# Attention with an error-mixing stage on eight cores: another order for the start of the mixing stage

**Profile.** The page is one execution under the profiler, slowest core; times in us unless marked ns, Lnnn a source line. Parts: engine busy times, 40 slices in busy tenths (PEclk is TensorE's granted clock), DMA queues, the critical chain, the costliest instruction groups (busy, mean ns, idle before and its releaser), DMA issues.

```text
span 521.2 us, 11011 instructions; the slowest of 8 cores (516.6 to 521.2 us)
## 1 busy us (share of the span) xinstructions
PE 484.2 (93%) x4108; PEld 195.1 (37%) x4108; DVE 424.0 (81%) x1159; ACT 332.1 (64%) x423; POOL 81.6 (16%) x133
## 2 busy tenths in 40 slices
PE   3999887989999999999999999999999999998996
PEld 1466543334333332323232322213213224336885
DVE  3877599899999999999999999999999951105773
ACT  2364424455476777888878787877886888980000
POOL 1734006361202000210000000000101001110322
PEclk9899898999999999999999999999999999997999
DMA  7568724620044000009050000003001004100001
GB/s 195 190 166 154 186 82 61 103 92 23 21 62 82 22 2 22 22 2 122 2 163 0 2 2 2 1 1 97 28 2 42 0 11 141 34 1 2 12 33 42
DMA packets 28647, 29.02 MB, mean 56 GB/s; under 512 B 3729, under 2 KB 27538, under 8 KB 28594
## 3 DMA queue, kind: packets, MB, share of 16 engines
q1 hardware_dynamic: 24770, 22.42, 18.5%
q10 hardware_dynamic: 2704, 2.62, 2.1%
q0 software_dynamic: 1120, 3.28, 2.1%
HBM read 17.44 MB, written 10.75 MB: 54 GB/s over the span
## 4 chain that ended last, share of the span: by engine, by line
PE 53%; DVE 31%; issue 8%; ACT 5%; DMA 1%; SPq 0%; DVEq 0%; POOLq 0%; POOL 0%; ACTq 0%
DVE pmax L2105 19%; PE acc L1820 14%; PE slot L1751 10%; DVE sums L2100 7%; PE pbank L521 6%; PE score L1782 6%; ACT prob L2029 3%; PE pbank L454 2%; DVE sums L2094 2%; PE score L1022 2%; PE score L1831 2%; DMA x_all<-x_in 1%; PE acc L1046 1%; DVE pmax L2100 1%; PE slot L993 1%
## 5 line engine op out<-in xcount | busy, mean ns | idle before, releaser
L2029 ACT ACTIVATE prob<-score 128x1024 f32<-128x1024 f32 (+3 forms) x320 | 269.6, 896 | 66.9 <-PE score L1782 32.5
L2105 DVE TENSOR_REDUCE pmax<-slot 128x1 f32<-128x512 f32 x336 | 210.5, 682 | 3.0 <-PE slot L1751 2.3
L1751 PE MATMUL slot<-kst,qst 64*128 64x512 f16 (+3 forms) x616 | 168.8, 351 | 12.2 <-DVE pmax L2100 6.1
L1820 PE MATMUL acc<-prob,val 128*17 128x512 f32 (+3 forms) x1280 | 149.0, 537 | 0.2 <-ACT yt L2014 0.2
L1782 PE MATMUL score<-qst,kst 64*128 64x512 f16 (+3 forms) x640 | 137.3, 353 | 2.1 <-ACT prob L2029 1.4
L2100 DVE CUSTOM_DVE_ANT_0 sums<-slot,mask_qk 128x256 bf16<-128x256 f32 (+3 forms) x256 | 111.8, 485 | 6.4 <-PE slot L1751 4.4
L1751 PEld LDWEIGHTS slot<-kst,qst 64*128 64x128 f16 x616 | 45.4, 94 | 163.9 <-DVE pmax L2105 102.1
L1782 PEld LDWEIGHTS score<-qst,kst 64*128 64x128 f16 x640 | 36.3, 94 | 46.6 <-ACT prob L2029 36.5
L1789 PE MATMUL score<-mask_kq,pick 64*128 64x64 f16 x512 | 38.7, 192 | 0.0
L1820 PEld LDWEIGHTS acc<-prob,val 128*17 128x17 f32 x1280 | 21.6, 95 | 37.9 <-issue 32.4
L1789 PEld LDWEIGHTS score<-mask_kq,pick 64*128 64x128 f16 x512 | 30.8, 96 | 9.3 <-issue 0.9
(11 more groups left out here) (176 smaller groups left out, 434.1 us busy)
## 6 DMA issues: line engine op xcount, KB each, us to landing
qst<-q_scratch SPq DMA_DIRECT2D x24, 128.0 KB, 5.8
kst<-k_scratch SPq DMA_DIRECT2D x18, 128.0 KB, 5.0
xn_scratch<-xn SPq DMA_DIRECT2D x4, 512.0 KB, 8.7
q_scratch<-part SPq DMA_DIRECT2D x8, 256.0 KB, 3.5
k_scratch<-part SPq DMA_DIRECT2D x8, 256.0 KB, 4.0
y_scratch<-yt POOLq DMA_DIRECT2D x8, 256.0 KB, 2.4
x_all<-x_in SPq DMA_DIRECT2D x3, 512.0 KB, 7.8
earlier<-y_scratch SPq DMA_DIRECT2D x3, 512.0 KB, 4.6
```

The lines of the kernel that those rows point to most:

```text
L1751: last = nc.tensor.matmul(slot[w % SLOTS][:, at:at + wd], qst[c % BUFS][rows_of(h), column(n, h), P * i:P * (i + 1)], kst[seg][rows_of(h), ...
L1820: last = nc.tensor.matmul(acc[PAD * h:PAD * h + VW, cut(c, j):CH], val[:, j, VW * (QH * n + h):VW * (QH * n + h + 1)], p[:, h % 2, 0:wd], ...
L2029: nc.scalar.activation(prob[(2 * b + half) % (2 * PROBS)][:, :, 0:wd], score[r % 2][:, :, 0:wd], ACT.Exp, scale=by).then_inc(exp_done, 1)
L2105: last = nc.vector.tensor_reduce(dst, src, AX.X, ALU.max)
```

**Old kernel.**

| what | value |
|---|---|
| median of 3 runs | 521.69 us (520.4 to 522.25) |
| profiled execution, its own time | 522.96 us |
| its span, slowest core (7) | 521.2 us |
| spans of the 8 cores | 516.6 to 521.2 us |
| busy on core 7: TensorE / VectorE / ScalarE / GpSimd | 484.2 / 424.0 / 332.1 / 81.6 us |
| mean granted TensorE clock, core 7 | 0.977 |

**Reference program.**

```
xn = layernorm(x)                                   # x: (4, 2048, 256), 16 heads of 16
q, k = heads(split(xn @ W_attn)); v = heads(xn)
y  = softmax(causal(q k^T * scale)) v
e  = v[1:] - y[:-1]                                 # error of each row
qa = -leaky_relu(-q[1:] * scale); ka = sigmoid(0.02 * heads(xn[:-1] @ W_k2) * scale)
w  = tril(qa ka^T)                                  # linear, no softmax
y2 = concat(0, w e)
out = x + merge(y) @ W_proj + merge(y2) @ W_proj + ffn(xn)
```

**Change tried.** The early units get eight bank entries of their own: units 3 and 4 use slot1 and slot2, unit 5 uses slot0 after unit 0's mask, units 6 and 7 use the banks of units 1 and 3. The rounds become units 0 to 2, 3 to 5, 6 and 7. VectorE runs `early_keep` first, then one mask, the division, and the other masks. TensorE runs tile 0's state products ahead of round 1, turns tile 1 ahead of round 2, and runs tile 0's `apply` after round 2. For later tiles the turning stays between `apply` and `update`.

```diff
-    ROUND = 3
-    UNITS = EARLY_TILES * NQ
+    ROUNDS = (range(0, 3), range(3, 6), range(6, 8))
+    MASKED_BEFORE = (0, 1, 4)
...
     def inner_bank(k, a):
-        return early_abank[(NQ * k + a) % ROUND] if k < EARLY_TILES else abank[a]
+        return early_abank[NQ * k + a] if k < EARLY_TILES else abank[a]
...
     def early_inner(pe, x):
-        units = [divmod(u, NQ) for u in range(ROUND * x, min(ROUND * (x + 1), UNITS))]
+        units = [divmod(u, NQ) for u in ROUNDS[x]]
         if x == 0:
             wait(pe, "turned")
             wait(pe, "exped")
         else:
-            pe.wait_ge(am_done, START + min(ROUND * x, UNITS - ROUND))
+            wait(pe, "state")
+            pe.wait_ge(am_done, START + MASKED_BEFORE[x])
...
         def update(k):
             pe.wait_ge(snew_done, START + k)
             if k == 0:
-                pe.wait_ge(am_done, START + 2 * ROUND)
+                pe.wait_ge(am_done, START + NQ)
...
-        early_inner(pe, 1)
         wait(pe, "state")
         carried(0)
+        early_inner(pe, 1)
         attended(0)
+        turn(pe, 1)
+        early_inner(pe, 2)
         apply(0)
-        early_inner(pe, 2)
         for k in range(NT):
             if k:
                 carried(k)
                 attended(k)
                 apply(k)
+                if k + 1 < NT:
+                    turn(pe, k + 1)
             if k + 1 < NT:
-                turn(pe, k + 1)
                 update(k)
...
-        masks(0, range(2))
+        keep_state()
+        masks(0, range(1))
         attention(0)
-        masks(0, range(2, 3))
-        keep_state()
-        masks(0, range(3, NQ))
+        masks(0, range(1, NQ))
         masks(1, range(NQ))
...
         early_abank = [bank.rearrange("p (i t) -> p i t", t=P)
-                       for bank in (slot[0][:, :], score[1][:, 1, :], score[1][:, 0, :])]
+                       for bank in (slot[0][:, :], score[1][:, 1, :], score[1][:, 0, :],
+                                    slot[1][:, :], slot[2][:, :], slot[0][:, :],
+                                    score[1][:, 1, :], slot[1][:, :])]
```

**Effect.** New time over old: 0.9913, so faster.

The changed kernel takes 515.83 us (median of 6 runs, 513.87 to 516.27) against 520.5 us (6 runs, 518.17 to 522.25) before, measured together. The ratio is 0.9913, 95% interval 0.9893 to 0.9933: 4.5 us faster, 3.5 to 5.6 us by the interval.

The account below looks back on a forecast made before the run. TensorE ends last, held up in this stretch by VectorE and then by its own clock. Terms 2.1 + 0.3 + 2.9 = 5.3 us bring tile 2's start near 476.4; forecast 516.6 us, range 515.2 to 519.3.

Parts of the forecast that it names:

- Idle time, said to be 2.1 us + 0.3 us: TensorE's 2.10 us idle after the first turning and 0.34 us wait ahead of tile 2's inner products both go.
- round three arrive just after the fourth mask: Tile 0's four masks done at about 473.6 us, TensorE reaching the third round of early inner products at about 473.8.
- The state step moved into idle time, and two places free of masks: VectorE's 0.48 us state step moves to idle time, freeing two places, so units 3 and 4 need no mask.
- The clock stays at full speed without the pause: Between first turning and tile 2, with no pause of 2 us, TensorE's clock should stay full instead of 0.50.
- What that was worth, said to be 2.9 us: Full clock gives back 0.84 error, 0.50 state, about 0.4 y, 0.9 second round, 0.3 third round: 2.9 us.
- A core whose clock fell less gains less, but it was not the slowest: Cores whose clock dropped less before tile 2 gain less than 5.3 us, but were not the slowest core.
- the clock falls all the same: TensorE's half-speed chain before tile 2 lasts until about 480; 1.5 us gained, near 520.2 us; no separate chance given.
- falls later and covers tile 2 as well: Low clock starts later, covers tile 2's products, eats the 1.5 us: 521.6 us; no separate chance given.

**Why the prediction was right, and which term of its sum was too large.**

**The whole.** The prediction was 516.6 us, range 515.2 to 519.3. Measured: 515.83 us against 520.5 before in the same runs, ratio 0.9913 (0.9893 to 0.9933), so 4.5 us gained where the sum of the prediction's terms said 5.3. (The forecast itself is 5.1 us under the 521.69 us it started from; the 0.2 us between the two has no term.)

**The main cause.** TensorE no longer waits for VectorE's third mask between the first turning and the second round of inner products. Before, it stood idle there for 2.10 us on every core; after, TensorE's longest wait in this part is 0.30 us. From the first inner product of the early units to tile 2's first one (called the stretch here) it takes 7.45 us on all cores, where the kernel before takes 9.61 us on its one core at full clock and 9.62 us on all cores when its gap is filled with useless products. These 2.2 us, and 0.2 us in the tiles behind, together 2.4 of the 4.5 us, are gained in every execution that was profiled. When the old wait was put into the new kernel and filled with useless products, the stretch was 9.58 us: the wait alone carries this part.

**Idle time, said to be 2.1 us + 0.3 us.** Right: 2.2 us in the stretch. The forecast had round three arrive just after the fourth mask; it came 0.30 us early and waits, so the stretch ends up 7.45 us and not the 7.3 us forecast. Against that, a gain of 0.2 us in the tail wasn't foreseen. In the kernel before, tile 1's state products wait for GpSimd's addition to the state, which can start only when VectorE, busy until then with its last early masks and a division, has masked tile 0's part; in the changed kernel GpSimd starts it 1.1 us after tile 2's first inner product and not 1.4, and nothing waits.

**The state step moved into idle time, and two places free of masks.** Right: the step runs from 467.42 us, before the first mask, and delays nobody. Its 0.48 us were not the gain: before, it ran from 472.86 us, behind the third mask, and TensorE, which went on at 472.99, waited for the mask. What the move brings is the two banks it frees, so that the second round needs the first mask and not the third. With the new banks, the early step and the new order of the masks, but TensorE's old order kept, the stretch was 8.25 us, and the mean span of the cores 513.4 us against 516.1 before. So these three together bring the larger part, and the new order of TensorE 0.8 us of stretch by leaving one short wait instead of three. The three were not tried one by one.

**The clock stays at full speed without the pause.** Right, on every core of every profiled execution of the changed kernel. The pause is the cause and not the order: with the old wait put back, empty, all 16 profiled cores fell to 0.50 and the stretch took 11.1 to 14.2 us; filled with products, all 8 stayed at 1.00 at 9.58 us. (That was on another chip; on the first chip of the empty wait a longer fill, 34 matmul records in place of 18, kept all 8 cores at 1.00 as well.)
**What that was worth, said to be 2.9 us.** This is the term that was too large. 2.9 us is what the low clock cost the three slowest cores of one execution (12.4 us of stretch against 9.6). In the same execution four cores paid 1.5 us and one nothing, with the same idle time of 2.10 us; the average of the eight is 1.8 us. Over many executions the price is lower still: with the gap of the old kernel filled with useless products (clock 1.00 in the stretch on all 16 profiled cores), the mean span of the cores fell by 0.65 us on one chip (515.6 to 515.0, good to about 0.3 us) and by 0.8 us on another (516.0 to 515.2, less certain), and the total not at all that could be measured (ratio 1.0004, 0.9986 to 1.0021). The mean granted clock rose with it, from 0.9880 to 0.9900 and from 0.9877 to 0.9904, which over such spans is 1.1 and 1.4 us of full-speed clock (an estimate). So the clock is about 1 us of the gain on the average core. "A core whose clock fell less gains less, but it was not the slowest" was the step that failed: the cost on the slowest core of one trace was taken for the cost in the kernel's time. In other executions the low clock falls to other cores (over 17 executions of the old kernel on one chip the mean clock of a core was anywhere from 0.982 to 0.993), and the slowest core can be slow for what happened earlier, as in the changed kernel, where it had the common stretch of 7.46 us and had begun it last. The same sum with 0.8 us would be 3.2 us, and beside the old kernel on that second chip the changed one had a mean span 3.4 us shorter (512.7 against 516.0).

**What stays open.** The first comparison measured 4.5 us (3.5 to 5.6), the mean spans elsewhere 3.4; about 1 us of the 4.5 has no cause shown. In the first comparison the clock may have fallen oftener or for longer in the old kernel (seven cores of eight in its one profiled execution, at 1.8 us on average), or the difference is noise at the edge of the interval. The low mean clock of that execution (0.977 on the slowest core) doesn't decide it, since 8 to 15 us at 0.81 near the start of the program, far from the change, are in it. Only one execution of the old kernel was profiled. Nor is it known why a low clock costs so much more behind the same wait in the new order (3.6 us on the average core) than in the old.

**The rivals of the prediction.** That the clock falls all the same (520.2 us), or falls later and covers tile 2 as well (521.6 us), didn't happen: it was 1.00 in the whole stretch on all cores, and tile 2's products behind it ran at 1.00 too.

**What to carry to other kernels.**

A wait of 2 us on another engine in the middle of TensorE's work is worth removing for itself, and by its order: look for a buffer that is already free, and give the step that frees it to an idle moment. What the clock adds behind such a wait has to be averaged over all cores and several executions, and not read from the slowest core of one trace. To tell a wait from its clock, fill the wait with products nobody reads, count its matmul records in the trace (an FP32 product here has two), and compare the same stretch on every core.

**What the runs showed of the hardware.**

- The same idle time of 2.10 us left one core at full clock and seven with a stretch at half clock, in one execution of one program: 9.6, 11.2 or 12.4 us for identical work. The Trainium skill, "TensorE: Matmul & The Clock Gate", section "What's actually happening", states that the number of matmuls that run slow varies from run to run with the phase of the chip's free-running watch. These three values, from core to core of one execution, agree with it; the phase itself is in no trace here.
- An idle time of 2.23 us in the changed order cost more, 1.6 to 4.6 us of clock on 16 cores of 16. Why it never went without loss there wasn't tried.
- Useless work costs nothing in the stretch when it fits the gap: 18 matmul records in 2.17 us left the stretch at 9.62 us, where core 5 had had 9.61 us with the gap empty and its clock kept.
